# A first mixture of 36 blocks, four of them shared by two experts, and a stage barrier without the next norm's operations

## The diff under test

A context (`beside`) puts back the record of an engine's last operation, so that the operations of the next norm no longer count at the barrier. The mixture pads every expert to half blocks of 64 rows: the largest number of halves is 71, so 36 blocks are enough. 32 of them hold whole blocks, and four (in the order of the work the 5th, 13th, 21st and 29th) hold the two halves of two experts, with two loads of weights each (40 loads in all). The products of a shared block run for each half of its rows with that half's weights, the two halves in alternation. GpSimd now works out which expert each load belongs to, and the weight loads wait for that in place of the slots.

```diff
-BLOCK = 128
-BLOCKS = (2 * TILES * P + E * (BLOCK - 1)) // BLOCK
+HALF_BLOCK = P // 2
+HALVES = (2 * TILES * P + E * (HALF_BLOCK - 1)) // HALF_BLOCK
+BLOCKS = -(-HALVES // 2)
+SHARED = E // 2
+WHOLE = BLOCKS - SHARED
+LOADS = WHOLE + 2 * SHARED
...
+    @contextmanager
+    def beside(self, engine):
+
+        last = self.last.get(engine)
+        yield
+        if last:
+            self.last[engine] = last
+        else:
+            self.last.pop(engine, None)
...
-        self.moments.dve(g)
-        self.dve_z(g - 1)
-        self.dve_zT(g - 2)
+        with self.k.beside("dve"):
+            self.moments.dve(g)
+            self.dve_z(g - 1)
+            self.dve_zT(g - 2)
...
     def pool_final(self, g):
+        with self.k.beside("pool"):
+            self.pool_scales(g)
+
+    def pool_scales(self, g):
...
     def act_final(self, g):
-        self.act_z(g - 1)
-        self.act_twice(g - 1)
-        self.act_zT(g - 2)
+        with self.k.beside("act"):
+            self.act_z(g - 1)
+            self.act_twice(g - 1)
+            self.act_zT(g - 2)
...
-            blocks, ends = k.small[:, 1112:1120], k.small[:, 1120:1128]
-            steps = scratch[:, 128:256].rearrange("p (e n) -> p e n", e=E)
-            dve.step(nc.vector.tensor_tensor(steps, counts.unsqueeze(2).to_broadcast([P, E, 16]),
-                                             k.block_steps.unsqueeze(1).to_broadcast([P, E, 16]), ALU.is_gt))
-            dve.step(nc.vector.reduce_sum(blocks, steps, AX_X))
-            dve.step(nc.vector.tensor_tensor_scan(ends, k.ones_wide[:, 0:E], blocks, 0.0, ALU.mult, ALU.add))
-            dve.step(nc.vector.tensor_tensor(start, ends, blocks, ALU.subtract))
-            dve.step(nc.vector.tensor_scalar(start, start, float(BLOCK), None, ALU.mult))
-            past = scratch[:, 128:128 + BLOCKS * E].rearrange("p (n e) -> p n e", e=E)
-            dve.step(nc.vector.tensor_tensor(past, ends.unsqueeze(1).to_broadcast([P, BLOCKS, E]),
-                                             k.count_up[:, 0:BLOCKS].unsqueeze(2).to_broadcast([P, BLOCKS, E]), ALU.is_le))
-            owner = scratch[:, 448:448 + BLOCKS]
-            dve.step(nc.vector.reduce_sum(owner, past, AX_X))
-            dve.step(nc.vector.tensor_scalar(owner, owner, float(E - 1), None, ALU.min))
-            dve.step(nc.vector.tensor_copy(k.block_expert, owner))
+            whole_ends, half_ends, shift = self.ends[:, 0], self.ends[:, 1], self.ends[:, 2]
+            start, limit = scratch[:, 128:136], scratch[:, 136:144]
+            rounded, odd = scratch[:, 144:152].bitcast(U32), scratch[:, 152:160].bitcast(U32)
+            whole = scratch[:, 160:168].bitcast(U32)
+            bits = HALF_BLOCK.bit_length() - 1
+            dve.step(nc.vector.tensor_scalar(rounded, counts, float(HALF_BLOCK - 1), None, ALU.add))
+            dve.step(nc.vector.tensor_scalar(whole, rounded, bits + 1, None, ALU.logical_shift_right))
+            dve.step(nc.vector.tensor_scalar(odd, rounded, bits, 1, ALU.logical_shift_right, ALU.bitwise_and))
+            dve.step(nc.vector.tensor_tensor_scan(whole_ends, k.ones_wide[:, 0:E], whole, 0.0, ALU.mult, ALU.add))
+            dve.step(nc.vector.tensor_tensor_scan(half_ends, k.ones_wide[:, 0:E], odd, 0.0, ALU.mult, ALU.add))
+            dve.step(nc.vector.tensor_scalar(half_ends, half_ends, half_ends[:, E - 1:E], float(2 * BLOCKS),
+                                             ALU.subtract, ALU.add))
+            nc.vector.tensor_tensor(start, whole_ends, whole, ALU.subtract).then_inc(self.ends_in.up(), 1)
+            dve.wait_ge(self.ends_in)
+            nc.vector.tensor_scalar(limit, whole_ends, float(P), None, ALU.mult)
+            nc.vector.tensor_scalar(start, start, float(P), None, ALU.mult)
+            dve.step(nc.vector.tensor_tensor(shift, half_ends, odd, ALU.subtract))
+            dve.step(nc.vector.scalar_tensor_tensor(shift, shift, float(HALF_BLOCK), limit, ALU.mult, ALU.subtract))
...
+            in_half = before.rearrange("p (n e) -> p n e", e=E)
+            dve.step(nc.vector.tensor_tensor(in_half, place3, limit.unsqueeze(1).to_broadcast([P, 32, E]), ALU.is_ge))
+            dve.step(nc.vector.tensor_tensor(in_half, in_half, shift.unsqueeze(1).to_broadcast([P, 32, E]), ALU.mult))
+            dve.step(nc.vector.tensor_tensor(place3, place3, in_half, ALU.add))
...
+    def pool_experts(self):
+
+        k, nc, pool = self.k, self.k.nc, self.k.pool
+        tables = k.slab[7][0:1, 3328:3328 + 2 * LOADS * E].rearrange("p (n i e) -> p n i e", n=2, e=E)
+        passed, behind, within = tables[:, 0], tables[:, 1], k.slab[7][0:1, 3968:3968 + LOADS]
+        doubled = k.slab[7][0:1, 4032:4040]
+        first = k.first_half[0:1].unsqueeze(2).to_broadcast([1, LOADS, E])
+        whole_ends, half_ends = self.ends[0:1, 0], self.ends[0:1, 1]
+        pool.wait_ge(self.ends_in)
+        nc.gpsimd.tensor_tensor(behind, first, half_ends.unsqueeze(1).to_broadcast([1, LOADS, E]), ALU.subtract)
+        pool.step(nc.gpsimd.tensor_scalar(doubled, whole_ends, 2.0, None, ALU.mult))
+        nc.gpsimd.tensor_scalar(within, k.first_half[0:1], -1.0, doubled[:, E - 1:E], ALU.mult, ALU.add)
+        pool.step(nc.gpsimd.tensor_tensor(passed, first, doubled.unsqueeze(1).to_broadcast([1, LOADS, E]), ALU.subtract))
+        nc.gpsimd.tensor_scalar(within, within, 0.0, 1.0, ALU.max, ALU.min)
+        pool.step(nc.gpsimd.tensor_scalar(tables, tables, 1.0, 0.0, ALU.add, ALU.max))
+        pool.step(nc.gpsimd.tensor_tensor(behind, behind, within.unsqueeze(2).to_broadcast([1, LOADS, E]), ALU.add))
+        pool.step(nc.gpsimd.tensor_scalar(tables, tables, 1.0, None, ALU.min))
+        pool.step(nc.gpsimd.tensor_tensor(passed, passed, behind, ALU.mult))
+        for n in (4, 2, 1):
+            pool.step(nc.gpsimd.tensor_tensor(passed[:, :, 0:n], passed[:, :, 0:n], passed[:, :, n:2 * n], ALU.add))
+        nc.gpsimd.tensor_scalar(k.block_expert[0:1], passed[:, :, 0], float(E - 1), None, ALU.min).then_inc(self.experts_in.up(), 1)
...
-    RING, HALVES, ROWS = 4, 2, 4
+    RING, HALVES, ROWS, SHARED_AT = 4, 2, 4, (4, 12, 20, 28)
 
     def __init__(self, k):
         self.k = k
+        self.order, self.loads_of = [], []
+        for j in range(BLOCKS):
+            shared = j in self.SHARED_AT
+            n = WHOLE + self.SHARED_AT.index(j) if shared else j - sum(at < j for at in self.SHARED_AT)
+            self.order.append(n)
+            first = sum(len(loads) for loads in self.loads_of)
+            self.loads_of.append([first, first + 1] if shared else [first])
...
+    def buffer(self, load):
+
+        return (load + 3) % self.RING
+
+    def parts(self, j):
+
+        loads = self.loads_of[j]
+        rows = P // len(loads)
+        return [(slice(rows * i, rows * i + rows), self.buffer(load)) for i, load in enumerate(loads)]
...
-        for i, w in enumerate((self.gate[j % self.RING], self.up[j % self.RING])):
-            mm = products(self.k.nc, bank[:, 512 * i:512 * i + self.half],
-                          [(self.rowsT[j % 2][:, c, :], w[:, c, at:at + self.half]) for c in range(DC)])
+        for i, w in enumerate((self.gate, self.up)):
+            for c in range(DC):
+                for rows, b in self.parts(j):
+                    mm = self.k.nc.tensor.matmul(bank[rows, 512 * i:512 * i + self.half], self.rowsT[j % 2][:, c, rows],
+                                                 w[b][:, c, at:at + self.half], start=(c == 0), stop=(c == DC - 1))
...
-        products(nc, bank[:, 0:D], [(self.hidT[j % 2][:, m, :], self.down[j % self.RING][:, m, :]) for m in range(self.MT)]).then_inc(use.fills(self.y_use[j]), 1)
+        for m in range(self.MT):
+            for rows, b in self.parts(j):
+                mm = nc.tensor.matmul(bank[rows, 0:D], self.hidT[j % 2][:, m, rows], self.down[b][:, m, :],
+                                      start=(m == 0), stop=(m == self.MT - 1))
...
-                pe.wait_ge(self.ring[j % self.RING], j // self.RING + 1)
+                for load in self.loads_of[j]:
+                    pe.wait_ge(self.ring[self.buffer(load)], load // self.RING + 1)
...
-        sp.wait_ge(*self.router.slots_in())
+        sp.wait_ge(self.router.experts_in)
+        block_of = [j for j, loads in enumerate(self.loads_of) for _ in loads]
...
-            if j >= self.RING:
-                sp.wait_ge(*self.uses.filled(self.y_use[j - self.RING]))
...
-            e = nc.sync.value_load(k.block_expert[0:1, j:j + 1], min_val=0, max_val=E - 1)
-            nc.sync.dma_start(self.wbuf[j % self.RING], k.d["L0_ffn_w"][bass.ds(e, 1), :, :].rearrange(
-                "e p n -> p (e n)")).then_inc(self.ring[j % self.RING].up(), 16)
+            for i, load in enumerate(self.loads_of[j]):
+                if load >= self.RING:
+                    sp.wait_ge(*self.uses.filled(self.y_use[block_of[load - self.RING]]))
+                n = self.order[j] if self.order[j] < WHOLE else 2 * self.order[j] - WHOLE + i
```

(57 more changed lines are left out.)

## The computation

```python
def _L0_ffn_ref(x, w_router, w_gate, w_up, w_down):      # x: 2048 tokens x 256
    logits = jnp.einsum('th,eh->te', xf, w_router)       # 8 experts
    probs = jax.nn.softmax(logits, axis=-1)
    topw, topi = jax.lax.top_k(probs, 2)
    topw = topw / jnp.sum(topw, axis=-1, keepdims=True)
    onehot = (topi[..., None] == jnp.arange(E)).astype(x.dtype)
    combine = jnp.einsum('tk,tke->te', topw, onehot)
    gate = jax.nn.silu(jnp.einsum('th,eih->eti', xf, w_gate))   # 704 hidden
    up = jnp.einsum('th,eih->eti', xf, w_up)
    down = jnp.einsum('eti,ehi->eth', gate * up, w_down)
    return jnp.einsum('eth,te->th', down, combine)
...
x = x + _L0_ffn_ref(_layernorm(x, axis=-1), L0_ffn_w_router, ...)   # and eleven other sublayers
```

## The kernel as it stood

| what | before |
|---|---|
| time, median of 3 runs | 2567.51 us (2557.69 to 2570.22) |
| the profiled execution's own time | 2568.09 us |
| its span in the trace | 2566.6 us |
| TensorE matmuls busy | 2334.7 us, 91% of the span |
| VectorE busy | 1213.7 us, 47% |
| ScalarE busy | 924.7 us, 36% |
| GpSimd busy | 571.4 us, 22% |
| DMA, mean of the span | 89 GB/s |

### One profiled run, no edit

The page is one execution under the profiler, slowest core; times in us unless marked ns, Lnnn a source line. Parts: engine busy times, 40 slices in busy tenths (PEclk is TensorE's granted clock), DMA queues, the critical chain, the costliest instruction groups (busy, mean ns, idle before and its releaser), DMA issues. The chain is left out here.

```text
span 2566.6 us, 34511 instructions
## 1 busy us (share of the span) xinstructions
PE 2334.7 (91%) x13610; PEld 1588.7 (62%) x13630; DVE 1213.7 (47%) x2321; ACT 924.7 (36%) x2502; POOL 571.4 (22%) x587
## 2 busy tenths in 40 slices
PE   6885999998899789899999999699986899989999
PEld 5774777777577464433566656588863488744555
DVE  5764322247588563676334411400016466767442
ACT  2211222233575272465322322122213465525331
POOL 1541322231100101212454400233212100143110
PEclk9987999999899999999999999699998999989999
DMA  5016887850001000300000000423316733110000
GB/s 172 1 33 243 316 300 295 330 198 11 1 2 55 0 2 1 136 1 33 1 1 1 1 1 1 135 98 99 95 42 255 298 149 142 49 29 1 9 9 17
DMA packets 75815, 228.49 MB, mean 89 GB/s; under 512 B 9535, under 2 KB 52933, under 8 KB 65414
## 3 DMA queue, kind: packets, MB, share of 16 engines
q1 hardware_dynamic: 68326, 209.03, 22.2%
q0 software_dynamic: 7328, 17.26, 2.0%
HBM read 180.78 MB, written 47.27 MB: 89 GB/s over the span
## 5 line engine op out<-in xcount | busy, mean ns | idle before, releaser
L222 PE MATMUL psum<-arena 128*128 128x256 f32 (+4 forms) x3712 | 983.6, 422 | 16.0 <-ACT arena L232 3.9
L222 PEld LDWEIGHTS psum<-arena 128*128 128x128 f32 (+1 forms) x3716 | 679.6, 186 | 275.2 <-issue 125.4
L264 POOL TENSOR_SCALAR x_moments<-x_moments 128x4 f32<-128x4 f32 x48 | 12.4, 259 | 843.7 <-DVE x_moments L257 843.3
L2054 DVE TENSOR_REDUCE small<-psum 128x4 f32<-128x1024 f32 (+1 forms) x112 | 137.0, 1223 | 118.3 <-PE psum L1965 65.3
L1245 POOL DMA_INDIRECT l_out<-arena,slot_tables x79 | 78.2, 990 | 405.8 <-ACT arena L1491 231.8
L2027 ACT ACTIVATE arena<-psum,small 128x128 f32<-128x128 f32 (+1 forms) x384 | 148.8, 414 | 53.6 <-DVE small L2054 53.6
L3714 PE MATMUL psum<-arena 128*128 128x512 bf16 x752 | 165.1, 379 | 0.8
L1520 DVE TENSOR_TENSOR arena<-arena,psum 128x352 f32<-128x352 f32 x78 | 40.6, 521 | 234.0 <-ACT arena L1469 234.0
L2065 DVE COPY arena<-psum 128x512 f32<-128x512 f32 x224 | 143.6, 680 | 1.8 <-PE psum L1976 1.5
L1960 PE MATMUL psum<-arena 32*128 32x128 f32 (+1 forms) x1280 | 134.2, 341 | 0.0
L3714 PEld LDWEIGHTS psum<-arena 128*128 128x128 bf16 x768 | 75.0, 98 | 90.4
(11 more groups left out here) (360 smaller groups left out, 3468.2 us busy)
## 6 DMA issues: line engine op xcount, KB each, us to landing
arena<-L_ffn_w_in SPq DMA_DIRECT2D x39, 2176.0 KB, 8.7
arena<-L_ffn_W_in SPq DMA_DIRECT2D x16, 1024.0 KB, 7.9
positions<-arena SPq DMA_DIRECT2D x16, 1024.0 KB, 5.2
arena<-positions SPq DMA_DIRECT2D x16, 1024.0 KB, 8.0
arena<-l_out SPq DMA_DIRECT2D x16, 512.0 KB, 8.0
positions<-arena SPq DMA_DIRECT2D x16, 512.0 KB, 5.0
arena<-positions SPq DMA_DIRECT2D x16, 512.0 KB, 8.8
l_out<-arena SPq DMA_DIRECT2D x2, 2048.0 KB, 13.2
```

The source lines that it names most:

```text
L222: last = nc.tensor.matmul(out, lhsT, rhs, start=(n == 0), stop=(n == len(pairs) - 1))
L2054: nc.vector.reduce_max(self.minus_top(h), use.bank(u).rearrange("p (h l) -> p h l", l=L), AX_X, negate=True).then_inc(self.topped.up(), 1)
```

## Timing with the edit

New time over old: 0.9978, so close to no change.

| what | before | after |
|---|---|---|
| time, median of 20 runs each | 2568.34 us | 2560.52 us (2554.07 to 2566.91) |
| ratio to before | 1 | 0.9978 (95%: 0.9969 to 0.9987) |
| the profiled execution's own time | 2568.09 us | 2554.07 us |
| its span | 2566.6 us | 2552.8 us |
| TensorE matmuls busy | 2334.7 us | 2313.2 us |

The change made the kernel faster by 7.8 us in the medians, not by the 18 us of the forecast; by the ratio the gain is 0.22%, 5.7 us (3.3 to 8.0), which is within 0.5%. 2560.52 us lies inside the range of 2541 to 2563, near its upper end.

The account below looks back on a forecast made before the run. TensorE was taken to bound the first mixture, at 8.20 us a block. The terms -24.6 + 2.8 + 6 + 0.7 - 3 = -18 us gave 2550 us, between 2541 and 2563, with 0.66 for faster by over 0.5%.

Parts of the forecast that it names:

- Three blocks fewer: First mixture: 36 blocks run for 39, at 8.20 us each, taking 24.6 us off the path that sets the end.
- The two halves of a shared block overlap: Shared blocks' 64-row products on TensorE: a pair costs 9% more than one, at most 0.7 us a block, 2.8 in all.
- The weights: Mixture's weight loads: some released only one block ahead land about 1.2 us late; 4 to 10 us, taken as 6.
- The router: Router chain: three more 256-element operations at about 0.42 us each, small ones replacing the table of 312; about 0.7 us.
- The barrier: TensorE's 38.4 us of waits for VectorE ahead of turning transposes: mostly necessary work, 3 us of gain counted.
- The strongest way to the other side: Shared blocks' halves do not overlap: 31 us in place of 2.8, and with weight waits about 2577 us.

## Review

### Why the prediction was right on the direction and wrong on the size

The kernel got faster by 0.2 to 0.3%, 7.8 us in the medians; 18 us were forecast, and the range of 2541 to 2563 us held the 2560.52 us only near its end. The gain comes from three blocks fewer and from the barrier. **The main cause of the shortfall is the weights of the shared blocks: with four buffers TensorE waited 11.3 us for them, nine times in 36 blocks, and with a fifth buffer, all else equal, one wait of 1.7 us was left, the block loop fell from 319.0 to 306.2 us, and the kernel to 2546.1 us (ratio 0.9911, 0.9896 to 0.9926).**

- *Three blocks fewer are 24.6 us off the path that sets the end.* Right as a term: a block still takes 8.20 us where nothing waits. The loop itself, from the first gate product to the last output product, got only 6.5 us shorter (325.6 to 319.0 us).
- *The two halves of a shared block overlap, at most 0.7 us a block.* The mechanism is right: sixteen 64-row products take 2.59 us, eight full ones 2.53 us. With the weight waits gone a shared block and the two behind it took 0.85 us over three whole ones, 3.4 us for all four.
- *The weights: a lead of one block against 8.7 us to land, so loads land 1.2 us late, once or twice per shared block, 6 us.* This step failed, in its size. The mechanism was named, and the leads were right: the second load of a shared block and the loads of the three blocks behind it are issued only one block ahead. But it counted too few of them as late, and all by the same amount: nine waits came at the four shared blocks, of 0.3 to 3.5 us each, and the fifth buffer took 12.8 us off the loop. And 8.7 us was a median over all loads: just ahead of the fourth shared block a store of 2 MB runs, the weights took 10.6 us (median of 440 to 486 us), and TensorE stood still for 3.5 us; no run left that store out, so its share of the wait is not shown. That a transfer needs longer was not itself the matter: with five buffers the median was 9.9 us and almost nothing waited, and before the change a load beside the same store took 14.0 us and nothing waited for it. The lead decides.
- *TensorE's clock* had no term. Behind the wait of 3.5 us the granted clock of the stretch from 470 to 480 us was 0.83, a part of it at 1.2 GHz instead of 2.4, and the sixteen products that take 2.59 us elsewhere took 3.99 us: 1.4 us more for a wait, and a part of the 12.8 us. In two further traces with four buffers the wait at this place was 3.5 and 3.7 us, and the products took 3.90 and 4.07 us. The first block starts at the lower clock in every kernel (a granted clock of 0.50 at its start), and what that costs differs by trace: it took 9.44 us until the next (226.93 to 236.37 us) for 8.14 before, but 8.05 us when the same changed kernel ran again. So it is no cost of the change.
- *The router, 0.7 us, with GpSimd's steps beside the chain.* "Beside" was not free, and this step failed too: from the counts to the first turned rows the kernel took 24.5 us before, 28.0 us after, and 25.2 us with GpSimd's steps left out. The same one-hot comparisons took 1490 ns beside GpSimd and 1219 ns without. Whether VectorE's own new operations cost the 0.7 us is not resolved: the unchanged router took 24.5 us in one trace and 25.1 us in another.
- The Trainium skill, "SBUF — State Buffer", section "Who interferes with whom", states that a VectorE instruction with two inputs in SBUF contends with a GpSimd instruction that reads SBUF, and that the order of issue decides which of the two is blocked. The traces agree in part: an addition of two 256-column tensors took 820 ns beside a GpSimd operation of 2.48 us that had started before it, 424 ns without; but the multiplication right behind it, two inputs as well and inside the same GpSimd operation, took 425 ns, as it does without.
- *The barrier, 3 us, out of the 38.4 us of waits ahead of the turning transposes.* The wrong rows: those waits were 38.3 us after the change, as good as unchanged. One place of the gain was found, the start of the L2 attention stage. There the first eviction had been held back for the last, unrelated norm operation on GpSimd, and came 5.94 us behind VectorE's statistics; with the new barrier, alone or with the mixture, it came 3.08 us behind them, 2.86 us sooner. The barrier alone brought 7.4 us (4.4 to 10.5), and only 2.86 us of it was traced to a place.

By these prices the mixture is -24.6 + 3.4 + 12.8 + 3.5 = -4.9 us, and alone it measured -4.1 us (1.0 to 7.2 us faster). The forecast had given it -15 us: +3.4 instead of +2.8, +12.8 instead of +6, +3.5 instead of +0.7. (Some 0.5 us of the 12.8 is the first block, which took 8.91 us with five buffers, and not weights.) The barrier paid back some of that, 7.4 us instead of 3; as it had been priced from rows that did not move, that was luck. The parts alone add up to 11.5 us, where two comparisons of the whole change, 0.9978 and 0.9967, agree on 5 to 8 us; the intervals meet, and the rest stays open. The strongest way to the other side, halves that do not overlap, did not happen.

### What to carry to other kernels

When a unit of work takes two buffers of a ring instead of one, count the lead of every load behind it, in units and in microseconds, not the bandwidth: one buffer more was worth 13 us here, and the arena had room for it. Price a landing time by the busiest stretch that it will meet, here the one where a large store runs, and not by the median. At a barrier ask which operation behind it needs none of what it waits for; the one such wait found here stood on VectorE, which starts the stage, and not on TensorE, which is the fullest.

### What the runs showed of the hardware that was not expected

GpSimd operations on a single partition slow VectorE's on all 128: with them beside it the router's chain took 2.8 us longer, and an operation on 8 columns (L1160) took 0.59 us beside GpSimd, 0.17 us without. Not every operation is slowed: a comparison of 256 columns just before (L1170) took 0.42 us with them and without. The longest of the GpSimd operations took 2.48 and 3.01 us for 640 elements on one partition; how long they take alone was not measured.
